# Products with V issued for two key tiles at a time, with four probability buffers and one running sum

**Trace summary.** The page is one execution under the profiler, slowest core; times in us unless marked ns, Lnnn a source line. Parts: engine busy times, 40 slices in busy tenths (PEclk is TensorE's granted clock), DMA queues, the critical chain, the costliest instruction groups (busy, mean ns, idle before and its releaser), DMA issues. The chain is left out here.

```text
span 1840.1 us, 41903 instructions
## 1 busy us (share of the span) xinstructions
PE 1615.4 (88%) x17404; PEld 1117.9 (61%) x17404; DVE 1377.3 (75%) x2339; ACT 976.5 (53%) x1721; POOL 1005.6 (55%) x484
## 2 busy tenths in 40 slices
PE   4489999999999999999999999999946388888887
PEld 2256666666666666666666666666624277777766
DVE  6468777877877787877787787778786678877872
ACT  4246666656656666665665666666522244444442
POOL 0437766777776777776677777677774011110110
PEclk9799999999999999999999999999966699999999
DMA  5653344443334444334444333442312000000000
GB/s 172 159 168 96 95 113 116 113 133 96 95 105 117 113 114 121 96 95 115 114 115 130 96 95 103 116 116 69 82 32 69 1 3 4 7 6 7 6 6 12
DMA packets 82221, 157.25 MB, mean 85 GB/s; under 512 B 39504, under 2 KB 47968, under 8 KB 81264
## 3 DMA queue, kind: packets, MB, share of 16 engines
q1 hardware_dynamic: 82032, 154.57, 30.9%
HBM read 67.43 MB, written 8.39 MB: 41 GB/s over the span
## 5 line engine op out<-in xcount | busy, mean ns | idle before, releaser
L519 POOL TENSOR_TENSOR acc<-acc,PR 128x1024 f32<-128x1024 f32 (+1 forms) x352 | 862.0, 2449 | 176.3 <-ACT PR L581 144.1
L581 ACT ACTIVATE PR<-sc 128x512 f32<-128x512 f32 (+1 forms) x832 | 451.2, 597 | 179.8 <-PE sc L818 172.5
L632 DVE TENSOR_REDUCE mx<-ring 128x1 f32<-128x512 f32 x768 | 480.5, 680 | 7.4 <-PE ring L793 7.2
L793 PE MATMUL ring<-KS,QS 96*128 96x512 f16 x768 | 269.6, 384 | 19.6 <-DVE mx L632 17.1
L832 PE MATMUL out_ps<-PR,V 128*32 128x128 f32 x6656 | 277.2, 280 | 4.0 <-issue 3.9
L818 PE MATMUL sc<-QS,KS 128*128 128x128 f16 (+1 forms) x3328 | 256.3, 220 | 27.6 <-DVE QS L655 26.9
L559 ACT ACTIVATE Kh<-ring,bk_c 128x512 f16<-128x512 f32 (+1 forms) x256 | 152.0, 595 | 232.3 <-PE ring L771 232.3
L818 PEld LDWEIGHTS sc<-QS,KS 128*128 128x128 f16 (+1 forms) x3328 | 220.0, 99 | 81.4 <-DVE QS L655 33.4
L627 DVE SCALAR_TENSOR_TENSOR Kl<-ring,bk_c,Kh 128x512 f16<-128x512 f32 (+1 forms) x256 | 159.2, 633 | 115.4 <-ACT Kh L559 113.1
L612 DVE TENSOR_TENSOR cTl<-ctx_w,cTh 128x1024 f16<-128x1024 f32 x120 | 173.9, 1449 | 87.8 <-ACT cTh L541 87.8
L784 PE MATMUL ring<-wvh,cTh 128*128 128x256 f16 (+1 forms) x832 | 228.6, 275 | 1.6 <-DVE Kl L627 1.6
(11 more groups left out here) (177 smaller groups left out, 2054.9 us busy)
## 6 DMA issues: line engine op xcount, KB each, us to landing
ctx_w<-in_ctx_T SPq DMA_DIRECT2D x32, 1601.0 KB, 7.0
KS<-Kh SPq DMA_DIRECT2D x512, 100.1 KB, 2.2
KS<-Kl SPq DMA_DIRECT2D x256, 100.1 KB, 2.2
QS<-q_rows SPq DMA_DIRECT2D x32, 192.0 KB, 3.1
q_rows<-qh SPq DMA_DIRECT2D x16, 256.0 KB, 4.8
xN<-in_x SPq DMA_DIRECT2D x4, 512.0 KB, 5.5
q_rows<-ql SPq DMA_DIRECT2D x8, 256.0 KB, 4.9
out_dram<-res SPq DMA_DIRECT2D x8, 256.0 KB, 2.1
```

Of the source, the lines that this page charges most:

```text
L519: pool.tensor_tensor(a, a, PR[p_buf(b, t)][0:r, :], ALU.add).then_inc(acc_done, 1)
L581: act.activation(PR[p_buf(b, t)][0:m, 512 * (j % 2):512 * (j % 2) + 512], sc[j % SC][0:m, :], ACT.Exp).then_inc(exped, 1)
L632: dve.tensor_reduce(mx[:, p, g:g + 1], bank[:, :], AX.X, ALU.max).then_inc(out_ring["B"], 1)
L793: last = pe.matmul(bank[:, :], QS[q.par][0:96, p, :], KS[q.par][0:96, p, 512 * g:512 * g + 512], start=True, stop=True)
```

**Starting point.**

- time, median of 3 runs: 1845.89 us (1843.81 to 1846.12)
- profiled execution: its time, its span: 1841.85 us, 1840.1 us
- TensorE matmuls (PE) busy: 1615.4 us, 88%
- VectorE (DVE) busy: 1377.3 us, 75%
- GpSimd (POOL) busy: 1005.6 us, 55%
- ScalarE (ACT) busy: 976.5 us, 53%
- products with V, first and last start: 118.6 us, 1396.3 us

**Reference program.**

```python
q = _split_heads(Q @ W_Q + b_Q)
k = _split_heads(K @ W_K + b_K)
v = _split_heads(V @ W_V + b_V)
scores = jnp.einsum('bhqd,bhkd->bhqk', q, k) * inv_sqrt_dk
weights = jax.nn.softmax(scores, axis=-1)
out = jnp.einsum('bhqk,bhkd->bhqd', weights, v)
combined = out.transpose(0, 2, 1, 3).reshape(B, S, D_MODEL)
return combined @ W_O + b_O
...
x = x + _L0_xattn_ref(_layernorm(x, axis=-1), ctx_1024, ctx_1024, ...)
x = x + _L0_attn_ref(_layernorm(x, axis=-1), ...)
x = x + _L0_ffn_ref(_layernorm(x, axis=-1), ...)
```

**Patch.** There are four buffers PR in place of three, taken in turn over the batches' borders; the buffer of tile t is free once the products and the sum of the tile four before it are done. There is one acc in place of two; GpSimd starts a batch's sum once TensorE has read the one before it. TensorE does products in the steps with odd t alone: tile 0 in step 1, tiles 1 and 2 in step 3, and so on to tiles 9 and 10 in step 11, with tiles 11 and 12 after the last use of the batch. Before, the products of tile 11 stood in step 12, ahead of the use M.

```diff
--- before.py
+++ after.py
@@ -395,8 +395,8 @@
         KS = [sb(f"KS{i}", [P, NPAIR, KPAD], F16) for i in range(2)]
         V = [sb(f"V{i}", [P, KT, D], F32) for i in range(2)]
         QS = [sb(f"QS{i}", [P, NPAIR, P], F16) for i in range(2)]
-        PR = [sb(f"PR{i}", [P, NPAIR * P], F32) for i in range(3)]
-        acc = [sb(f"acc{i}", [P, NPAIR * P], F32) for i in range(2)]
+        PR = [sb(f"PR{i}", [P, NPAIR * P], F32) for i in range(4)]
+        acc = sb("acc", [P, NPAIR * P], F32)
         mx = sb("mx", [P, NPAIR, NG], F32)
         nmx = sb("nmx", [P, NPAIR], F32)
         mparts = sb("mparts", [P, NPAIR, 2], F16)
@@ -439,13 +439,12 @@
             sem("scored"), sem("exped"), sem("pv_done"), sem("acc_done"), sem("summed"), sem("outed"))
 
         def p_buf(b, t):
-            return (t + b.par) % 3
+            return (b.n * KT + t) % 4
 
         def p_before(b, t):
 
-            if t >= 3:
-                return t - 3, 0
-            return max(s for s in range(KT) if (s + 1 - b.par) % 3 == (t + b.par) % 3), 1
+            tile = b.n * KT + t - 4
+            return divmod(tile, KT) if tile >= 0 else None
 
         with nc.Block() as block:
             @block.sync
@@ -507,11 +506,11 @@
                     for t in range(1, KT):
                         pool.wait_ge(exped, b.total(2 * KT, 2 * t + 2))
                         r = rows(t)
-                        a = acc[b.par][0:r, :]
+                        a = acc[0:r, :]
                         if t == 1:
-                            if b.back >= 2:
-
-                                pool.wait_ge(summed, b.n - 1)
+                            if b.back >= 1:
+
+                                pool.wait_ge(summed, b.n)
                             pool.tensor_tensor(a, PR[p_buf(b, 0)][:, :], PR[p_buf(b, 1)][:, :],
                                                ALU.add).then_inc(acc_done, 1)
                         else:
@@ -570,11 +569,12 @@
 
                 def step(b, q, r):
                     for t in range(KT):
-                        s, before = p_before(b, t)
-                        if b.back >= before:
-
-                            act.wait_ge(pv_done, (b.n - before) * KT + s + 1)
-                            act.wait_ge(acc_done, (b.n - before) * (KT - 1) + max(s, 1))
+                        before = p_before(b, t)
+                        if before is not None:
+
+                            n, s = before
+                            act.wait_ge(pv_done, n * KT + s + 1)
+                            act.wait_ge(acc_done, n * (KT - 1) + max(s, 1))
                         m = rows(t)
                         for j in (2 * t, 2 * t + 1):
                             act.wait_ge(scored, b.total(2 * KT, j + 1))
@@ -839,7 +839,7 @@
                     for p in range(NPAIR):
                         o, j = p // 4, p % 4
                         last = pe.matmul(out_ps[32 * j:32 * j + 32, 1, o, :], ones[:, 0:32],
-                                         acc[b.par][:, P * p:P * p + P], start=False, stop=True,
+                                         acc[:, P * p:P * p + P], start=False, stop=True,
                                          skip_group_check=True, tile_position=(0, 32 * j))
                     last.then_inc(summed, 1)
 
@@ -876,13 +876,15 @@
                             key_use(q, r, n)
                         if t == 0 and prev is not None:
                             totals(prev)
-                        if t >= 1:
-                            products(b, t - 1)
+                        if t % 2:
+                            for before in range(max(t - 2, 0), t):
+                                products(b, before)
                         for n in uses[first:]:
                             key_use(q, r, n)
                     if q is not None:
                         key_use(q, r, len(NUMBERED) - 1)
-                    products(b, KT - 1)
+                    for before in (KT - 2, KT - 1):
+                        products(b, before)
 
                 for i, n in enumerate(K_USES):
                     if i >= RING:
```

**After the run.** Run time went up by 1.6%.

The changed kernel takes 1872.97 us (median of four runs, 1872.68 to 1874.89) against 1844.85 us (four runs, 1840.92 to 1846.12): a ratio of 1.0158, 95% interval 1.0141 to 1.0176. That is 28 us lost where 30 us were forecast as gain.

The account below looks back on a forecast made before the run. The prediction took TensorE, busy for 964 of 1000 us, to bound the attention. From 1845.9 us it took 37 for saved visits and added 7 for ring-bank waits, giving 1816 us, range 1799 to 1836.

Parts of the forecast that it names:

- What a visit costs: Borders between 128-column and 32-column matmuls: entry and exit together cost 0.27 us, put at 0.24 us a visit.
- The end of a batch: Products of tiles 11 and 12, around M and the wait for QS (26.9 us over 31 batches): nothing won there.
- The buffers and the single sum: Single acc costs nothing, as GpSimd has slack; the fourth buffer keeps the exponentials free of the later products.
- What shortens TensorE's row of work shortens the kernel: Attention: TensorE, busy 964 of 1000 us, is the bound, so shortening its work shortens the kernel.
- five visits x 0.24: Products of tiles 0 to 10: six visits a batch instead of eleven, saving 0.24 us each over 31 batches, 37 us.
- Some is given back: Even steps: TensorE asks for ring banks faster than VectorE frees them; that wait, 16.9 us, rises by some 7 us.
- The way to the other side: Uneven steps idle, then swamp VectorE; five steps a batch lose 0.4 us each, 62 against 37, about 1871; slower: 0.05.

**Why the prediction was wrong.**

Forecast were 1816 us, a gain; the changed kernel took 1873.0, a loss of 28 us. A batch goes in 13 steps, one a key tile, and the key side of the next batch passes in them through a ring of four PSUM banks. A visit is one stay of TensorE in the 32-column groups for products with V, and a merge puts the products of two key tiles into one visit.

The main cause: three of the products that were moved had filled time in which TensorE had to wait anyway, and beside another product they cost time of their own. With those three put back in their steps and all else left as changed, the kernel took 1838.1 us instead of 1873.0; the kernel before took 1843.1 beside it.

- **What a visit costs.** The prediction put the switch into and out of the 32-column products at 0.24 us a merged pair. That held: sixteen products and their borders took 0.67 us of TensorE's time, a second tile beside them 0.43, and steps 10 and 11, where one merge acts alone, went from 6.92 to 6.67 us. The page "TensorEngine Tiling (Array Packing)" of the Trainium skill, section "Key Properties", says that a change of tiling mode drains TensorE; that the way in and out costs time the trace shows, 0.24 us, while the array running empty is not seen in it.
- **The end of a batch.** Forecast as no gain, since VectorE and ScalarE set the wait for QS, the operand of the next batch's first scores. That held: from step 12 to those scores it was 3.16 us before and after.
- **The buffers and the single sum.** Forecast as free. That held: alone they gave 1843.5 against 1843.1 us.
- **"What shortens TensorE's row of work shortens the kernel" and "five visits x 0.24".** This step, that every merge saves its 0.24 us wherever it stands, failed. It took 96% busy for proof that TensorE is the limit at every point. Of the five merges one lay where TensorE is the limit (tiles 9 and 10, -0.25 us a batch), one was worth nothing (1 and 2), and three cost 0.43, 0.45 and 0.32 us, net (3 and 4, 5 and 6, 7 and 8). In steps 6 and 9 the matmuls that project the keys come to a ring bank that ScalarE and VectorE free at a fixed delay: from the step's scores to these matmuls it was 1.73 us in step 6 with the product inside and without it, and in step 9 the like stretch took 1.78 with it and 1.73 without. In steps 2 to 5 VectorE works ten microseconds without a gap, and the stretch took TensorE 9.92 us in both kernels, with the product of tile 3 and without. In such a place a product is free. Taken out, it saves next to none of its 0.67 us and costs 0.43 where it goes.
- **"Some is given back", 7 us.** Waits for ring banks were forecast to rise by this much. The term was mis-sized tenfold: five merges at 0.24 should have given 1.20 us a batch, and the batch grew by 0.95, so 2.15 x 31 = 67 us came back as waits. The existing waits for VectorE's reductions, 16.9 us, were taken as a small term to scale up. They lay in steps 4 and 5 (0.38 and 0.21 us in nearly every batch), on both sides of the product of tile 3, and were the sign that VectorE sets the pace there; in steps 6 and 9 no wait was drawn before the change. The way to the other side was named, five steps a batch that lose 0.4 us each, and its 1871 us came out close to 1873; that is luck, for its picture, VectorE idle during each doubled product and swamped after, is not what the trace shows. The longest new waits, in steps 6 and 9, are for a bank of keys, ahead of which VectorE itself had been idle (for 1.32 us in step 6); they are there because the product that filled the time is gone.

That the depth of the ring is what made two of the three merges costly was shown by giving it a fifth bank (taken from the scores): the kernel with pairs then took 1813.9 us and the kernel without them 1820.0, so the same order of products gained 6 us in place of losing 28, and steps 6 to 9 gained 0.24 us a merge. What is argued from the traces and not shown by a run with less work for VectorE is that VectorE's amount of work sets steps 2 to 5.

The page "Trainium Kernel Development and Optimization" of the Trainium skill, section "Performance Expectations", calls the busy time of matmuls a bad metric for how close a kernel is to roofline, since matmuls are pipelined. The trace bears out that this row hides waits as well: it showed 96% before, and yet the matmuls that project the keys in step 6 started 0.06 us after VectorE's release of their bank in each of 26 batches, with a product and the matmuls' overlapping tails drawn across the wait.

A schedule with six visits in other steps took 1853.2 us, 21 more than was worked out from these stretches. Half of that is a further product (tile 8) that had filled a wait as well, between matmuls for the reductions; the other half is a visit of three tiles in step 4, taken as free, which made its stretch 10.27 us long in place of 9.92. So a place beside a wait holds only as much work as the wait is long. Left open is whether the list of such places is complete now.

**What to carry to other kernels.**

Before work is moved on a nearly full engine, ask of each piece what the instruction behind it waits for: measure the distance of starts across it, and compare with when its operand or bank came free; a start a few hundredths of a microsecond after another engine's end, batch after batch (0.06 us here), is a wait, even if no idle time is drawn. A piece standing in such a wait is free where it is, and merging it elsewhere costs what it takes there (0.43 us here), however much the merge saves by itself. If buffers of a ring are what fixes the wait, one more of them can make the merge pay and be worth more than it: here 23 us for the bank, most of them in the steps that VectorE paces, then 6 for the pairs.

**What the runs showed of the hardware that was not expected.**

A tiny instruction of VectorE can take two microseconds beside GpSimd. Before, the scaling of 128x8 maxima (L647) had a median of 1.93 us and a minimum of 0.18. The timelines of VectorE and of GpSimd, before:

```profile
626.37 1.92 DVE L647 TENSOR_SCALAR mparts<-nmx 128x8 f16<-128x8 f32 x1
```

```profile
615.93 12.32 POOL L519 TENSOR_TENSOR acc<-acc,PR 128x1024 f32<-128x1024 f32 x5 [0.69 <-ACT PR L581]
```

GpSimd's run of additions ends at 615.93 + 12.32 = 628.25, the small instruction at 628.29. In all 26 batches in the middle of the trace the small instruction ended 29 to 34 ns after an addition did; in the changed kernel, where it starts later in the addition, its median is 1.17 us. The page "GPSIMD Engine Reference" of the Trainium skill, section "Specifications", says that GpSimd shares its SBUF interfaces with VectorE and contends with those of its instructions that run in a 2-port perf mode or have two inputs in SBUF; the trace agrees in that this instruction, which has one input, ends only with GpSimd's addition; in which mode it runs is not seen in it. It matters here since M, the matmuls that turn the maxima, waits for this result: 11.7 us of waits with three products put back, 13.4 us with pairs and five banks, 1.2 us before.
